# A four-layer chain on eight cores: the side work of layers one to four takes new places among the attention steps

## The chip, the cores and the metric

The program runs on all 8 NeuronCores of one Trainium2 chip, each with its own two of the 16 images and without any exchange between cores. The metric is the device time of the slowest core, in microseconds (us). A core has five engines with a queue each: PE (TensorE), DVE (VectorE), ACT (ScalarE), POOL (GpSimd) and SP (SyncE), which here only starts transfers. Each queue is worked off in order, and the queues meet only through semaphores.

## The reference, cut to what matters

Input and output are (16, 256, 32, 32) in float32. Four layers follow each other:

```python
# layer 1: per channel a 32x32 attention over rows
Q, K, V = Wq x + bq, Wk x + bk, Wv x + bv          # 256 -> 128 channels
y = softmax(Q K^T) V;  x = x + batchnorm(Wr y + br)
# layer 2: multi-head attention over the 1024 pixels, 8 heads of 32 channels
xn = group_norm(x, 32 groups);  q, k, v = w_qkv xn
x = x + w_proj (softmax(q k^T / sqrt(32)) v) + b_proj
# layer 3: linear attention
xn = group_norm(x, 16 groups);  k, v = kv_w xn + kv_b
q = softmax(k, over channels) / 16;  k = softmax(k, over pixels)
o = gelu(group_norm((k v^T) q));  x = xn + out_w o + out_b
# layer 4: filtered leaky ReLU
x = down2(leaky_relu(up2(x), 0.2) * sqrt(2))        # 12-tap separable filters
```

## The kernel before

The scores of layer 2 (8 heads, 1024 x 1024, for each of two images) are most of the work, and the kernel is built round them. An image has 4 **units** (a group of 4 heads and a half of the queries), and a unit has 8 **steps** (128 keys each), so 32 steps. Each step has two **half-steps** (two heads each), numbered 0 to 63 in an image; those of image 0 come first. In a half-step:

- PE makes the scores of two heads (`logits`, L1142), into banks 0 and 1 in turn, and, for a later unit, products whose row maxima are wanted (`max_product`, L1163). After the even half-steps it adds the step before to the result (`values`, L1182).
- ACT takes the exponential of each head (`exponentials`, L975) into one of three buffers `prob`.
- DVE takes the row maxima (`maxima`, L736). They run ahead: 18 half-steps of them (`FIRST_MAXIMA`) lie before the first score, and the last lie at half-step 43 of image 1.
- POOL adds up the probabilities of steps 1 to 6 of a unit, two adds of 128x1024 a step (`add`, L535 and L539). The first of a unit waits until the sums of the unit before have been taken (`sum_mm`).

Everything else is a **side event**, named by what it does and the image: `l0qa.1` is a projection of layer 1, `norm1a.0` and `norm1b.0` the halves of a group norm (DVE takes the statistics, PE averages them, POOL takes the root, DVE and ACT apply it), `q0a.1`, `k0b.1`, `v1b.0` are projections of layer 2, `join` and `rowmax` turn a unit's row maxima into a row of the stacked queries, `sum`, `raw` and `diva` to `divd` divide a unit by its sums, `proj` is the output projection, `kk`, `vv`, `rmax`, `qe`, `qn`, `kmax`, `ksub`, `kexp`, `ctx`, `qT`, `o2`, `gelu` and `z` are layer 3, `wu`, `hu`, `hd` and `wd` are layer 4.

The order is written out by hand in four tables. `FIRST` runs before the row maxima start, `AHEAD` among the 18 half-steps of maxima, `PERIOD` after numbered half-steps of either image, and `TAIL` behind the attention. Every engine goes through the same tables (`walk`) and does its own part of each event, so that a place in a table is a place in up to five queues at once.

```python
for pair in range(2):
    step(b, n, pair)
    for event in PERIOD[b].get(2 * n + pair, ()):
        side(event)
```

`BANK` names the PSUM bank of each product, and `BANK_FREED` what PE waits for before it writes there. The apply of the first norm, which both `norm1b.0` and `norm1b.1` come to, is this instruction of DVE, on channels 0 to 127 (ACT does the other half):

```python
dve.tensor_scalar(dst[:, 0, :], src[:, 0, :], ga[:, n, 0:1], gb[:, n, 0:1], ALU.mult, ALU.add)
```

Of the kernel before, what the change touches and what calls it, by code (L numbers as in the profile page):

```python
# [1567 lines left out]
```

## Time and profile before

| | |
|---|---|
| median of 3 runs | 519.41 us (518.52 to 519.80) |
| the profiled execution, its own time | 519.49 us |
| its span on core 0, the slowest core | 517.7 us |
| outside the span | 1.8 us |
| busy on core 0: PE, DVE, POOL, ACT | 458.4, 338.2, 240.2, 230.5 us |
| spans of the 8 cores | 512.1 to 517.7 us |

The profile is of one execution on the slowest core, and times in it count from the start of the span. A row of the timeline is one instruction or a run of like ones, with start, length, engine and line; in brackets stands how long the engine had been idle and what ended that. PE's matmuls are pipelined, so a busy PE can still be waiting for a part of that time. The granted clock is TensorE's: 1.00 is its upper level, 2.4 GHz, and 0.5 its lower, 1.2 GHz.

### The profile page before, as it was taken

Reading aid. Unit: us, or ns where it says so; the run is one execution under the profiler, and the core shown is the slowest. Engines: PE = TensorE matmul, PEld = TensorE weight load, DVE = VectorE, ACT = ScalarE, POOL = GpSimd, SP = SyncE. Lnnn points to the kernel's source line nnn. Section 1 sums busy time; section 2 is a strip of 40 time slices with the busy share of each in tenths; the row PEclk is TensorE's granted clock in tenths of the full one; section 3 lists DMA queues with packets and bytes.
Section 4 is the critical chain, followed back from the end, with each engine's and each line's share of the span. In section 5 each row is a group of like instructions: output and inputs, shape, how many; then the busy total and the mean of one; then the engine's idle time right before and its main releaser. Section 6 shows DMA issues by size and latency. Waiting matters only on the chain.

```text
span 517.7 us, 7791 instructions; the slowest of 8 cores (512.1 to 517.7 us)
## 1 busy us (share of the span) xinstructions
PE 458.4 (89%) x3096; PEld 237.3 (46%) x3096; DVE 338.2 (65%) x569; ACT 230.5 (45%) x407; POOL 240.2 (46%) x117
## 2 busy tenths in 40 slices
PE   0999694999999299999999999999989998996894
...
PEclk9978696899999699999999999999999999999697
...
DMA packets 10068, 20.20 MB, mean 39 GB/s; under 512 B 2288, under 2 KB 3312, under 8 KB 10032
## 3 DMA queue, kind: packets, MB, share of 16 engines
...
q14 instruction: 12, 0.10, 0.1%
...
## 4 chain that ended last, share of the span: by engine, by line
PE 71%; issue 11%; DVE 10%; DMA 3%; ACT 3%; ACTq 1%; POOLq 0%; POOL 0%; DVEq 0%
PE ps L1115 23%; PE ps L1142 14%; PE ps L1182 12%; PE ps L1163 10%; DVE mxh L736 4%; PE ps L1193 2%; PE ps L1404 2%; DMA ident<-in_ident 2%; PE ps L1393 1%; PE ps L1361 1%; DMA ks<-lo 1%; DVE st L615 1%; ACTq L1104 1%; ACT qe L1093 1%; PE ps L1277 1%
## 5 line engine op out<-in xcount | busy, mean ns | idle before, releaser
L539 POOL TENSOR_TENSOR acc<-acc,prob 128x1024 f32<-128x1024 f32 x80 | 187.1, 2381 | 5.9 <-ACT prob L975 5.7
L736 DVE TENSOR_REDUCE mxh<-ps 128x1 f32<-128x512 f32 x256 | 160.7, 682 | 31.8 <-PE ps L1163 31.5
L975 ACT ACTIVATE prob<-ps 128x512 f32<-128x512 f32 x256 | 139.3, 595 | 93.9 <-PE ps L1142 90.9
L1142 PE MATMUL ps<-qs,ks 97*128 97x512 f32 x256 | 118.7, 475 | 0.5 <-ACT prob L975 0.5
L1163 PE MATMUL ps<-ks,qs 96*128 96x512 f32 x256 | 103.7, 425 | 6.6 <-DMA ks<-lo 4.8
L535 POOL TENSOR_TENSOR acc<-prob 128x1024 f32<-128x1024 f32 x16 | 37.7, 2376 | 95.3 <-ACT prob L975 69.2
L1142 PEld LDWEIGHTS ps<-qs,ks 97*128 97x128 f32 x256 | 47.4, 190 | 73.4 <-ACT prob L975 58.0
L1182 PE MATMUL ps<-prob,vo 128*32 128x512 f32 x512 | 68.2, 604 | 1.0 <-ACT prob L975 0.9
L1163 PEld LDWEIGHTS ps<-ks,qs 96*128 96x128 f32 x256 | 50.6, 199 | 23.5 <-DVE mxh L736 8.0
L548 POOL TENSOR_TENSOR rstd<-gve,minus_half 128x2 f32<-128x2 f32 x6 | 4.2, 701 | 121.0 <-DVE gve L645 121.0
L1115 PE MATMUL ps<-stream,wq 128*128 128x512 f32 x48 | 27.4, 736 | 11.9 <-DMA ident<-in_ident 11.9
L1115 PE MATMUL ps<-xn,wqk 128*128 128x512 f32 x64 | 33.5, 657 | 2.3 <-ACT xn L1024 2.3
L1003 ACT ACTIVATE hi<-ps,vec 128x512 fp32r<-128x512 f32 x16 | 11.0, 688 | 48.1 <-PE ps L1115 48.1
L1044 ACT ACTIVATE u<-ps 128x1024 f32<-128x1024 f32 x16 | 15.8, 1023 | 33.3 <-PE ps L1404 33.2
L1115 PE MATMUL ps<-wkv,xn 128*128 128x256 f32 x128 | 29.6, 383 | 0.9 <-ACT xn L1024 0.9
L1115 PEld LDWEIGHTS ps<-wkv,xn 128*128 128x128 f32 x128 | 23.8, 190 | 7.7 <-issue 4.3
L726 DVE SCALAR_TENSOR_TENSOR lo<-ps,vec,hi 128x512 fp32r<-128x512 f32 x16 | 12.1, 754 | 20.0 <-ACT hi L1003 20.0
L1115 PEld LDWEIGHTS ps<-stream,wq 128*128 128x128 f32 x48 | 11.2, 239 | 25.8 <-issue 13.8
L1115 PE MATMUL ps<-qe,wo 128*128 128x512 f32 x32 | 17.6, 696 | 4.9 <-ACT qe L1093 4.9
L1182 PEld LDWEIGHTS ps<-prob,vo 128*32 128x32 f32 x512 | 10.1, 107 | 23.6 <-issue 21.3
L836 DVE SCALAR_TENSOR_TENSOR k<-ps,b_z,xn 128x512 f32<-128x512 f32 x8 | 5.9, 742 | 21.8 <-PE ps L1115 21.8
L1115 PEld LDWEIGHTS ps<-xn,wqk 128*128 128x128 f32 x64 | 13.5, 215 | 14.7 <-issue 12.5
...
## 6 DMA issues: line engine op xcount, KB each, us to landing
...
```

Of the source, the lines that this page charges most:

```text
L535: pool.tensor_tensor(acc[:, heads, :], prob[:, before, heads, :], prob[:, now, heads, :], ALU.add)\
L539: pool.tensor_tensor(acc[:, heads, :], acc[:, heads, :], prob[:, now, heads, :], ALU.add)\
L726: dve.scalar_tensor_tensor(out=lo1[:, part, at], in0=ps[:, bank, :], scalar=v("b_qk", k), in1=hi1[:, part, at].bitcast(F32), op0=ALU.add, ...
L736: dve.tensor_reduce(mxh[:, k, e:e + 1], ps[:, max_bank(b, at), :], AX_X, ALU.max, negate=True).then_inc(max_ok.sem, 1)
L975: act.activation(prob[:, at % PROBS, h, :], ps[:, k % 2, :], ACT.Exp).then_inc(p_ok.sem, 1)
L1003: act.activation(hi1[:, part, hf * HALF:(hf + 1) * HALF], ps[:, bank, :], ACT.Identity, bias=v("b_qk", k)).then_inc(hi1_ok.sem, 1)
L1044: act.activation(u2[i][:, q // 2, q % 2, :, :].rearrange("p a n -> p (a n)"), both(bank), ACT.Prelu, alpha=SLOPE).then_inc(u2_ok.sem, 1)
L1115: ins = pe.matmul(dst, lhsT, rhs, start=(n == 0), stop=(n == len(pairs) - 1))
L1142: pe.matmul(ps[:, k % 2, :], ks[0:STACK + 1, (u // 2) * Q4 + h, s * P:(s + 1) * P], qs[0:STACK + 1, u, h, :], start=True, stop=True).then_ ...
L1163: pe.matmul(ps[:, max_bank(b, k), :], qs[0:STACK, u, head, (s // 2) * P:(s // 2 + 1) * P], ks[0:STACK, (u // 2) * Q4 + head, e * HALF:(e + ...
L1182: ins = pe.matmul(ps[DH * h:DH * h + DH, 4, :], vo[:, s, (u // 2) * Q4 + h, :], prob[:, (b * STEPS + n) % PROBS, h, :], start=(s == 0), st ...
L1193: ins = pe.matmul(ps[DH * h:DH * h + DH, bank, :], ones[:, :], src[:, h, :], start=start, stop=not start)
```

## The change

No instruction of the computation is added or dropped. The five tables are written anew: the events get another order in `FIRST` and `TAIL`, other half-steps in `PERIOD` and `AHEAD`, most get another bank, and the waits of `BANK_FREED` follow. Some events cross from one table to the next: `y0t.1`, `v0a.0` move from `AHEAD` into `FIRST`, `bias.0` from `FIRST` to half-step 49 of image 0, `wu10.0` leaves half-step 62 of image 1 for `TAIL`, and `diva3.1`, `divb3.1` come from `TAIL` to half-step 62. A few lines of the diff:

```diff
 PERIOD = (
     {
-        23: ("divb0.0", "divc0.0"), 27: ("norm1b.1", "divd0.0", "join2.0", "v1b.0"), 28: ("rowmax2.0",),
+        24: ("divc0.0",), 25: ("divd0.0",), 26: ("v1b.0",), 27: ("norm1b.1", "join2.0"),
...
     {
-        47: ("norm3a.0",), 48: ("norm3b.0", "sum2.1", "gelu.0"), 49: ("z0a.0", "raw2.1", "divc1.1"), 51: ("z0b.0",),
+        47: ("rowmax3.1", "o21a.0", "stats3a.0", "o21b.0"), 49: ("raw2.1", "stats3b.0", "norm3a.0"),
+        50: ("divd1.1", "gelu.0", "sum2.1", "norm3b.0", "z0a.0"), 53: ("z0b.0",), 55: ("diva2.1", "zt0.0", "z1a.0"),
...
 BANK = {
-    "z0b.0": 2, "z1a.0": 5, "z1b.0": 3, "wu00.0": 5, "wu01.0": 2, "hu00.0": 5, "hu01.0": 2, "hu02.0": 5,
+    "z1a.0": 2, "z1b.0": 7, "wu00.0": 2, "wu01.0": 2, "hu00.0": 2, "hu01.0": 6, "hu02.0": 2, "proj0a.1": 5,
```

The change has one line less ahead of the code, so its line numbers are one lower.

**The front, PE.** These are PE's rows in layer 1 before the change, where `stream,wq` are the projections `l0..`, `vT_0,xn` the two halves of the result of image 0 (`av0.0`, `av1.0`), and `qT_0,wr` is `wr0a.0` to `wr1b.0`:

```order
L1115 MATMUL ps<-stream,wq 128x512 x4
L1267 MATMUL ps<-ident 128x1
L1289 MATMUL ps<-vT_0,xn 32x32 x64
L1267 MATMUL ps<-ident 128x1
L1289 MATMUL ps<-vT_0,xn 32x32 x64
L1115 MATMUL ps<-stream,wq 128x512 x6
L1115 MATMUL ps<-qT_0,wr 128x512 x4
L1350 MATMUL ps<-vec,wp 128x1 x4
```

The same place in the change:

```order
L1114 MATMUL ps<-stream,wq 128x512 x2
L1266 MATMUL ps<-ident 128x1
L1288 MATMUL ps<-vT_0,xn 32x32 x64
L1114 MATMUL ps<-stream,wq 128x512 x4
L1266 MATMUL ps<-ident 128x1
L1288 MATMUL ps<-vT_0,xn 32x32 x64
L1114 MATMUL ps<-stream,wq 128x512 x2
L1114 MATMUL ps<-qT_0,wr 128x512 x3
L1114 MATMUL ps<-stream,wq 128x512 x2
L1114 MATMUL ps<-qT_0,wr 128x512
```

Two of the projections of image 1 now lie between the halves of the result, one behind them and one among the `wr`; the products of `bias.0` (L1350) are gone from here.

**The front, DVE.** These are DVE's rows at the first row maxima before the change. `qe<-k_0` is `y0t.1`, `lo` the low part of a stacked projection, `stat` the join of the first unit:

```order
L736 TENSOR_REDUCE mxh<-ps 128x1 x14
L710 STREAM_TRANSPOSE qe<-k_0 128x32x32
L736 TENSOR_REDUCE mxh<-ps 128x1 x2
L726 SCALAR_TENSOR_TENSOR lo<-ps,vec,hi 128x512
L736 TENSOR_REDUCE mxh<-ps 128x1 x4
L726 SCALAR_TENSOR_TENSOR lo<-ps,vec,hi 128x512
```

The same place in the change:

```order
L704 TENSOR_TENSOR k_0<-ps,t_0 128x512 x2
L709 STREAM_TRANSPOSE qe<-k_0 128x32x32
L735 TENSOR_REDUCE mxh<-ps 128x1 x14
L725 SCALAR_TENSOR_TENSOR lo<-ps,vec,hi 128x512
L735 TENSOR_REDUCE mxh<-ps 128x1 x8
L725 SCALAR_TENSOR_TENSOR lo<-ps,vec,hi 128x512
```

The transpose stands ahead of the first maximum, and the first `lo` comes after 14 maxima where it came after 16.

**The second image's norm among the steps, DVE.** These are DVE's rows at half-step 27 of image 0 before the change; `att` is `divd0.0`:

```order
L660 TENSOR_SCALAR ga<-rstd,vec 128x1 x2
L664 TENSOR_SCALAR gb<-gmn,ga,vec 128x1 x2
L671 TENSOR_SCALAR xn<-stream,ga,gb 128x1024
L771 TENSOR_TENSOR att<-att,ps 128x512
L744 TENSOR_REDUCE stat<-mxh 128x16
L736 TENSOR_REDUCE mxh<-ps 128x1 x2
```

The same place in the change:

```order
L770 TENSOR_TENSOR att<-att,ps 128x512
L735 TENSOR_REDUCE mxh<-ps 128x1 x4
L659 TENSOR_SCALAR ga<-rstd,vec 128x1 x2
L663 TENSOR_SCALAR gb<-gmn,ga,vec 128x1 x2
L670 TENSOR_SCALAR xn<-stream,ga,gb 128x1024
L743 TENSOR_REDUCE stat<-mxh 128x16
```

`att` has left the place between the apply and the join; the apply itself stays at half-step 27.

**The tail, ACT.** These are ACT's rows in layer 3 of image 1 before the change. `qe,qsum` is `qe0.1` or `qe1.1` (4 rows each), `v_1` are the evacuations `vv`, `k_1<-k_1` is `kexp`, and `qe<-qe,qrec` is `qn0.1` and `qn1.1`:

```order
L1078 ACTIVATE qe,qsum<-k_1,rmx 128x256 x4
L1016 ACTIVATE v_1<-ps 128x2x256 x2
L1078 ACTIVATE qe,qsum<-k_1,rmx 128x256 x4
L1016 ACTIVATE v_1<-ps 128x2x256
L1083 ACTIVATE k_1<-k_1 128x1024
L1016 ACTIVATE v_1<-ps 128x2x256
L1083 ACTIVATE k_1<-k_1 128x1024
L1030 ACTIVATE qe<-qe,qrec 128x256 x8
```

The same place in the change:

```order
L1077 ACTIVATE qe,qsum<-k_1,rmx 128x256 x8
L1015 ACTIVATE v_1<-ps 128x2x256
L1029 ACTIVATE qe<-qe,qrec 128x256 x4
L1015 ACTIVATE v_1<-ps 128x2x256
L1029 ACTIVATE qe<-qe,qrec 128x256 x4
L1015 ACTIVATE v_1<-ps 128x2x256
L1082 ACTIVATE k_1<-k_1 128x1024
L1015 ACTIVATE v_1<-ps 128x2x256
L1082 ACTIVATE k_1<-k_1 128x1024
```

Both halves of `qn` now stand ahead of the last two evacuations and of both exponentials `kexp`.

**The tail, DVE.** DVE's rows at the same place before the change, with `rmx` for `rmax0.1` and `rmax1.1`, `cmx` for `kmax0.1` and `kmax1.1`, `cmc` for `kmaxT.1` and `k_1<-k_1,ps` for `ksub`:

```order
L807 TENSOR_REDUCE rmx<-k_1 128x4
L793 TENSOR_TENSOR k_1<-ps,rowc 128x512 x2
L800 TENSOR_REDUCE cmx<-k_1 128x128 x2
L807 TENSOR_REDUCE rmx<-k_1 128x4
L811 TENSOR_REDUCE cmc<-ps 128x2
L818 TENSOR_TENSOR k_1<-k_1,ps 128x1024 x2
```

And in the change:

```order
L806 TENSOR_REDUCE rmx<-k_1 128x4
L792 TENSOR_TENSOR k_1<-ps,rowc 128x512 x2
L806 TENSOR_REDUCE rmx<-k_1 128x4
L799 TENSOR_REDUCE cmx<-k_1 128x128 x2
L822 RECIPROCAL qrec<-qsum 128x8
L810 TENSOR_REDUCE cmc<-ps 128x2
L817 TENSOR_TENSOR k_1<-k_1,ps 128x1024 x2
```

The second `rmx` and the reciprocal of `qn0.1` now stand ahead of `cmc`.

## Rows read from the trace of the kernel before

**Rows 1.** The page: busy tenths of PE and its granted clock, 40 slices.

```profile
PE   0999694999999299999999999999989998996894
PEclk9978696899999699999999999999999999999697
```

**Rows 2.** Busy time by stage: window, PE, PEld, DVE, ACT, POOL, PEclk.

```profile
12.00:87.00 75.00, 61.63 (x1126) 36.64 (x1126) 39.53 (x73) 14.36 (x19) 5.01 (x9) 0.82 0.30 78
87.00:109.00 22.00, 20.57 (x74) 13.47 (x74) 21.58 (x35) 3.25 (x5) 0.00 (x0) 0.84 0.27 63
230.00:290.00 60.00, 60.00 (x291) 28.12 (x290) 44.40 (x76) 33.80 (x63) 53.90 (x24) 1.00 0.23 53
```

**Rows 3.** Timeline of DVE and PE round the norm of image 1.

```profile
167.13 10.44 DVE L671 TENSOR_SCALAR xn<-stream,ga,gb 128x1024 f32<-128x1024 f32 x1 [0.31 <-PE ps L1115]
177.49 0.68 DVE L771 TENSOR_TENSOR att<-att,ps 128x512 f32<-128x512 f32 x1
178.40 0.37 PE L1173 MATMUL ps<-ident,stat 128*16 128x128 f32 x1 [9.44 <-DVE stat L744]
```

**Rows 4.** Timeline of POOL in unit 1 of image 0.

```profile
150.72 4.73 POOL L535 TENSOR_TENSOR acc<-prob 128x1024 f32<-128x1024 f32 x2 [3.52 <-PE ps L1193]
...
156.10 20.91 POOL L539 TENSOR_TENSOR acc<-acc,prob 128x1024 f32<-128x1024 f32 x9
180.77 2.35 POOL L539 TENSOR_TENSOR acc<-acc,prob 128x1024 f32<-128x1024 f32 x1 [3.76 <-ACT prob L975]
```

**Rows 5.** Line L671, all four of it: shortest, median, longest in ns.

```profile
L671 DVE TENSOR_SCALAR xn<-stream,ga,gb x4: 812/815/10435, 62.7 to 437.8; 128x1024 f32<-128x1024 f32 x4
```

**Rows 6.** Timeline of the front, layer 1 to the first stack.

```profile
43.53 2.04 DVE L710 STREAM_TRANSPOSE qT<-xn 128x1024 f32<-128x1024 f32 x1
50.11 3.67 PE L1115 MATMUL ps<-qT,wr 128*128 128x512 f32 x8 [0.37 <-issue]
53.62 0.95 PE L1350 MATMUL ps<-vec,wp 128*128 128x1 f32 x8
58.88 0.56 PE L1128 MATMUL ps<-mv,avg 128*128 128x4 f32 x2 [2.12 <-DVE mv L632]
64.11 8.68 PE L1115 MATMUL ps<-xn,wqk 128*128 128x512 f32 x16 [2.27 <-ACT xn L1024]
```

**Rows 7.** DVE's transpose among the first row maxima.

```profile
94.00 2.15 DVE L710 STREAM_TRANSPOSE qe<-k 128x1024 f32<-128x1024 f32 x1
```

**Rows 8.** The chain, on PE: values of steps, and side work between.

```profile
184.46 1.00 PE ps L1182 x8
187.79 1.00 PE ps L1182 x8
189.91 1.72 PE ps L1115 x4
192.58 0.99 PE ps L1182 x8
```

**Rows 9.** The layer-3 norm of image 0, PE timeline.

```profile
379.52 0.36 PE L1128 MATMUL ps<-mv,avg 128*128 128x4 f32 x2 [0.75 <-DVE mv L632]
385.24 1.96 PE L1115 MATMUL ps<-qe,wo 128*128 128x512 f32 x4 [1.42 <-ACT qe L1093]
```

**Rows 10.** PE at the first keys of layer 3, image 1.

```profile
439.19 1.10 PE L1115 MATMUL ps<-wkv,xn 128*128 128x256 f32 x4 [0.95 <-ACT xn L1024]
```

**Rows 11.** DVE and ACT by line, 439.19 to 466 us.

```profile
L807 DVE TENSOR_REDUCE rmx<-k 128x4 f32<-128x1024 f32 x2 | 2.4, 1218 | 0.0
L1030 ACT ACTIVATE qe<-qe,qrec 128x256 f32<-128x256 f32 x8 | 3.3, 495 | 1.0 <-DVE qrec L823 1.0
```

**Rows 12.** PE at the context product of layer 3, image 1.

```profile
456.27 5.46 PE L1361 MATMUL ps<-v,k 128*128 128x257 f32 x24 [0.36 <-ACT v L1016]
```

**Rows 13.** POOL at the second norm of image 0.

```profile
299.23 0.70 POOL L548 TENSOR_TENSOR rstd<-gve,minus_half 128x2 f32<-128x2 f32 x1 [6.97 <-DVE gve L645]
304.63 4.68 POOL L535 TENSOR_TENSOR acc<-prob 128x1024 f32<-128x1024 f32 x2 [4.70 <-PE ps L1193]
```

More of the change, by code:

```diff
@@ L69 @@
 FIRST = (
[6 rows of a table removed]
[6 rows of a table added]
 )
 AHEAD = {
-    6: ("y0t.1",), 7: ("q1a.0",), 9: ("q1b.0", "v0a.0"), 13: ("k1a.0",), 15: ("join0.0", "v0b.0"),
-    16: ("rowmax0.0", "k1b.0"), 17: ("wr0a.1",),
+    6: ("q1a.0",), 10: ("q1b.0",), 13: ("k1a.0",), 15: ("v0b.0", "join0.0"), 16: ("rowmax0.0", "k1b.0", "wr0a.1"),
 }
@@ L1204, in _ @@
-                "corr1.1": [(l0_sb, 1, 6)], "q0a.0": [(gn_v[0], 0, 6)], "q0b.0": [(sub0, 1, 2)],
-                "k0a.0": [(lo1_ok, 0, 1)], "k0b.0": [(lo1_ok, 0, 2)], "av0.1": [(lo1_ok, 0, 3)],
-                "av1.1": [(lo1_ok, 0, 4)], "q1a.0": [(y0_ok, 1, 1)], "q1b.0": [(y0_ok, 1, 2)],
-                "v0a.0": [(lo1_ok, 0, 5)], "k1a.0": [(v1_ok, 0, 1)], "v0b.0": [(lo1_ok, 0, 6)],
-                "rowmax0.0": [(lo1_ok, 0, 7)], "k1b.0": [(v1_ok, 0, 2)], "wr0a.1": [(row_ok, 0, 1)],
-                "v1a.0": [(lo1_ok, 0, 8)], "wr0b.1": [(res0, 1, 1)], "wr1a.1": [(v1_ok, 0, 3)],
@@ L1210, in _ @@
-                "rowmax1.0": [(res0, 1, 2)], "wr1b.1": [(res0, 1, 3)], "sum0.0": [(row_ok, 0, 2)],
-                "norm1a.1": [(res0, 1, 4)], "v1b.0": [(gn_v[0], 1, 6)], "rowmax2.0": [(att_ok, 0, 1)],
-                "q0a.1": [(v1_ok, 0, 4)], "q0b.1": [(row_ok, 0, 3)], "sum1.0": [(lo1_ok, 1, 1)],
-                "v0a.1": [(lo1_ok, 1, 2)], "k0a.1": [(v1_ok, 1, 1)], "k0b.1": [(lo1_ok, 1, 3)],
-                "v0b.1": [(lo1_ok, 1, 4)], "rowmax3.0": [(v1_ok, 1, 2)], "q1a.1": [(row_ok, 0, 4)],
@@ L1247, in _ @@
[L1247 to L1248 removed]
+                "corr1.0": [(l0_sb, 0, 1)], "l0qb.1": [(l0_sb, 0, 2)], "av0.0": [(l0_sb, 0, 3)],
+                "l0ka.1": [(l0_sb, 0, 4)], "l0kb.1": [(l0_sb, 0, 5)], "av1.0": [(l0_sb, 0, 6)],
+                "l0va.1": [(sub0, 0, 1)], "wr0a.0": [(sub0, 0, 2)], "wr0b.0": [(l0_sb, 1, 1)],
+                "wr1a.0": [(l0_sb, 1, 2)], "l0vb.1": [(y0_ok, 0, 1)], "wr1b.0": [(l0_sb, 1, 3)],
@@ new lines, in _ @@
+                "corr0.1": [(l0_sb, 1, 4)], "norm1a.0": [(y0_ok, 0, 2)], "corr1.1": [(l0_sb, 1, 5)],
+                "q0a.0": [(res0, 0, 2)], "q0b.0": [(sub0, 1, 2)], "k0a.0": [(lo1_ok, 0, 1)],
+                "k0b.0": [(lo1_ok, 0, 2)], "av0.1": [(lo1_ok, 0, 3)], "av1.1": [(lo1_ok, 0, 4)],
+                "v0a.0": [(y0_ok, 1, 1)], "q1a.0": [(y0_ok, 1, 2)], "q1b.0": [(v1_ok, 0, 1)],
+                "k1a.0": [(lo1_ok, 0, 5)], "v0b.0": [(lo1_ok, 0, 6)], "rowmax0.0": [(lo1_ok, 0, 7)],
+                "k1b.0": [(v1_ok, 0, 2)], "wr0a.1": [(row_ok, 0, 1)], "wr0b.1": [(lo1_ok, 0, 8)],
@@ new lines, in _ @@
+                "wr1a.1": [(res0, 1, 1)], "v1a.0": [(res0, 1, 2)], "wr1b.1": [(res0, 1, 3)],
+                "rowmax1.0": [(v1_ok, 0, 3)], "sum0.0": [(res0, 1, 4)], "norm1a.1": [(row_ok, 0, 2)],
+                "v1b.0": [(gn_v[0], 1, 6)], "rowmax2.0": [(att_ok, 0, 1)], "q0a.1": [(v1_ok, 0, 4)],
+                "q0b.1": [(row_ok, 0, 3)], "sum1.0": [(lo1_ok, 1, 1)], "k0a.1": [(lo1_ok, 1, 2)],
+                "k0b.1": [(lo1_ok, 1, 3)], "v0a.1": [(lo1_ok, 1, 4)], "rowmax3.0": [(v1_ok, 1, 1)],
+                "v0b.1": [(row_ok, 0, 4)], "bias.0": [(v1_ok, 1, 2)], "sum2.0": [(bias_ok, 0, 1)],
@@ new lines, in _ @@
+                "rowmax0.1": [(att_ok, 0, 2)], "q1a.1": [(row_ok, 1, 1)], "q1b.1": [(att_ok, 0, 3)],
+                "k1a.1": [(lo1_ok, 1, 5)], "sum3.0": [(lo1_ok, 1, 6)], "k1b.1": [(lo1_ok, 1, 7)],
+                "proj0a.0": [(lo1_ok, 1, 8)], "proj1a.0": [(att_ok, 0, 4)], "proj0b.0": [(x2_ok, 0, 1)],
+                "rowmax1.1": [(x2_ok, 0, 2)], "proj1b.0": [(x2_ok, 0, 3)], "v1a.1": [(row_ok, 1, 2)],
+                "norm2a.0": [(x2_ok, 0, 4)], "sum0.1": [(v1_ok, 1, 3)], "kk0.0": [(gn_v[1], 0, 5)],
@@ new lines, in _ @@
+                "kk1.0": [(k_ok, 0, 1)], "kk2.0": [(k_ok, 0, 2)], "kk3.0": [(k_ok, 0, 3)], "vv0.0": [(k_ok, 0, 4)],
+                "rowmax2.1": [(v_ok, 0, 1)], "vv1.0": [(row_ok, 1, 3)], "v1b.1": [(att_ok, 1, 1)],
+                "kmaxT.0": [(v_ok, 0, 2)], "vv2.0": [(v1_ok, 1, 4)], "vv3.0": [(cmc_ok, 0, 1)],
+                "sum1.1": [(v_ok, 0, 3)], "kmaxS.0": [(v_ok, 0, 4)], "ctx0a.0": [(ksub, 0, 2)],
+                "ctx1a.0": [(max_ok, 1, 128)], "qT1a.0": [(ctx_ok, 0, 1)], "o20a.0": [(qc_ok, 0, 1)],
@@ new lines, in _ @@
+                "qT1b.0": [(qc_ok, 0, 2)], "o20b.0": [(ctx_ok, 0, 2)], "rowmax3.1": [(qc_ok, 0, 3)],
+                "o21a.0": [(o2_ok, 0, 1)], "o21b.0": [(qc_ok, 0, 4)], "norm3a.0": [(o2_ok, 0, 2)],
+                "sum2.1": [(row_ok, 1, 4)], "z0a.0": [(o2_ok, 0, 3)], "z0b.0": [(o2_ok, 0, 4)],
+                "z1a.0": [(gn_v[2], 0, 5)], "z1b.0": [(att_ok, 1, 2)], "wu00.0": [(zs_ok, 0, 3)],
+                "wu01.0": [(u1_ok, 0, 1)], "hu00.0": [(u1_ok, 0, 2)], "hu01.0": [(att_ok, 1, 3)],
+                "hu02.0": [(u2_ok, 0, 1)], "hd00.0": [(u2_ok, 0, 2)], "sum3.1": [(u2_ok, 0, 3)],
@@ new lines, in _ @@
+                "hu03.0": [(p_ok, 1, 128)], "wu10.0": [(raw_ok, 1, 4), (x2_ok, 1, 1)], "hd01.0": [(u2_ok, 0, 4)],
+                "wu11.0": [(d1_ok, 0, 2)], "proj0b.1": [(u1_ok, 0, 3)], "hu10.0": [(x2_ok, 1, 2)],
+                "hu11.0": [(d1_ok, 0, 4)], "hu12.0": [(u1_ok, 0, 4)], "norm2a.1": [(x2_ok, 1, 3)],
+                "hu13.0": [(u2_ok, 0, 5)], "wd0.0": [(u2_ok, 0, 6)], "hd10.0": [(u2_ok, 0, 7)],
+                "kk0.1": [(x2_ok, 1, 4)], "kk1.1": [(gn_v[1], 1, 5)], "kk2.1": [(o3_ok, 0, 1)],
```

52 lines of the change are left out of this document (13 added, 39 removed), and 103 rows, old and new, of tables (BANK, FIRST, PERIOD, TAIL).

## The prediction, on record before the changed kernel ran

> **What bounds the kernel now.** I read the page's slices first. PE is busy at 0.9 or more in nearly all of them; there is one gap in the middle, with the clock low behind it, and the rest of what is not full lies at the start and at the end [rows 1]. The busy time by stage says the same: in 230 to 290 us, steps of attention, PE is busy 60.00 of 60.00 us at the granted clock 1.00, while DVE has 44.40, POOL 53.90 and ACT 33.80 [rows 2]. So in the middle PE's queue is the time, and moving an event from one half-step to another is worth only what it changes in PE's waits. Two stages are otherwise: the front to 87 us, where PE waits for chains through DVE, ACT and POOL, and 87 to 109 us, where DVE is busy 21.58 of 22.00 with row maxima [rows 2].
>
> The timeline of the middle shows the gap. DVE's apply of image 1's norm starts at 167.13 and takes 10.44 us; the other three of the same form take about 0.815 [rows 3, 5]. `divd0.0` (0.68) and the join come behind it, and PE stands 9.44 us for the join [rows 3]. In that time POOL runs its adds without a gap, from 150.72 to 177.01; when its queue is dry at 177.01 the apply ends too, 0.5 us later [rows 4, 3]. That is how I read this row: DVE is kept out of its operands for as long as POOL's adds follow each other, and gets through when POOL has run out of probabilities. 156.10 and 20.91 us for 9 adds is 2.32 us for one; the apply waited through four of them.
>
> The Trainium skill ("SBUF — State Buffer", section "Who interferes with whom") calls the port pair that DVE and GpSimd share an exclusive lock, held while an instruction runs. Taken one instruction at a time the apply would have ended within 2.35 + 0.82 us; the trace shows 10.44, so here the lock passes from add to add. By the row the stall stays as long as POOL's adds surround the apply; by the one-instruction reading it would be a chance event that a shift of half a step could remove (a rival below).
>
> **The change, part by part.** The sum is made on the profiled execution, 519.49 us, which is 0.08 above the median of 519.41.
>
> 1. Layer 1. `y0t.0`, the transpose of the result of image 0, ends at 45.57, but PE starts `wr0a.0` only at 50.11, since projections of image 1 come first [rows 6]. In the change two of them lie ahead, between the halves of the result, and two (`flipk.1`, `flipv.1`) behind the first `wr`. So `wr` can start at about 46.2 (0.6 for the evacuation that I allow), 3.9 earlier. The chain from there to the first projection of layer 2 at 64.11 was 14.0 us, of which PE waited 2.12 for the statistics and 2.27 for the applied norm [rows 6]. The projections of image 1 now in it add 1.9 (half of the 3.67 that eight such products take), so 46.2 + 15.9 = 62.1, or 2.0 less. A soft-max step of image 1 now ahead of the first low part on DVE gives back some 0.5: **-1.5**. Bounds: -3 (all of the start's gain but 1), and +1, as a wait that moves may move a stretch of low clock.
> 2. `y0t.1`, 2.15 us on DVE, stood in the stretch where DVE is the bound [rows 7, 2]; now it stands ahead of the first maximum, where DVE waits for PE. But it also filled a part of DVE's wait for `q1a`, about 1 us of which comes free: **-1.0** (0 to -2.15). `v0a.0` goes into a wait for a transfer, at nothing; uncovered it is at most 1.8 (four products of the eight that take 3.67 [rows 6]).
> 3. The apply of `norm1b.1` stays at half-step 27 behind the same adds, so the long instruction stays. Only `divd0.0` (0.68 [rows 3]) is no longer between it and the join: **-0.6** (0 to -0.7).
> 4. `bias.0`, 0.95 us of PE, stood right before a wait of 2.12 and cost nothing [rows 6]. At half-step 49 it stands among PE's back-to-back work: **+0.95**, sure within 0.1.
> 5. The gaps. The chain shows values at 184.46 and 187.79, a step of 3.33 us, and 4.79 for the step that has a product of 1.72 between its half-steps [rows 8]. So that side work costs 1.46: 0.26 of it lies in a wait for the exponentials which is there anyway. Behind the values (even half-steps) nothing is hidden, since PE works on there. By the tables 29 odd gaps had side work, now 26: 3 x 0.26 = **+0.8** (0 to +0.8).
> 6. Layer 3 of image 0. PE waits 0.75 for the statistics and 1.42 for the gelu ahead of `z0a.0` [rows 9]. In the change one half-step less of scores lies in that chain; I take half of the wait of 1.42 as what a half-step of scores covers there: **+0.75** (+0.5 to +1.3).
> 7. The handover to the tail. `wu10.0` leaves the period, but the second half of the statistics of image 1 is behind the other one: **+0.1** (-1 to +1, one such product group either way).
> 8. The tail of image 1. The first keys of layer 3 come at 439.19, the context product at 456.27: 17.08 us [rows 10, 12]. In between DVE takes two column maxima and two `rmax` of 1.22; the second `rmax` now lies ahead of the column maxima, which `kmaxT` waits for. On ACT both `qn`, 8 x 0.41 = 3.3 us in all, now lie ahead of the last evacuations and of both `kexp` [rows 11], and the context product waits for just these. Before, ACT did them while PE was on the context product. Of 1.2 + 3.3 us some 2.1 reach the context product, as ACT had 1.0 us of waiting there [rows 11] and DVE's 1.2 partly lies beside the 3.3: 17.08 to 19.2. With a little more behind it: **+2.4** (+1.5 to +2.6).
> 9. The order at the end of layer 4, where the last rows follow each other's evacuations: **+0.15** (0 to +0.5).
>
> Sum: -1.5 - 1.0 - 0.6 + 0.95 + 0.8 + 0.75 + 0.1 + 2.4 + 0.15 = +2.05; 519.49 + 2.05 = 521.5, which I give as **521.4** on the median. The sums of the bounds are 515 and 527.
>
> **Rivals.**
> *The front gives more, the tail takes less* (0.25). The front's terms at -3 and -1.5 and the tail's at +1.5 with the gaps at +0.3 give about 518.2, and down to 516. For it: the front's wait is idle time that a different order can really fill, while PE in the tail had work between; against it: two waits of 2.1 and 2.3 us follow each other in the front [rows 6], so an earlier start may only lengthen them.
> *The stall goes* (0.08): the apply meets a POOL without work, or only one add of 2.35. Then 8 to 10 us go, with the low clock behind it: 521.4 - 10 = 511. For it speaks that POOL ran dry at 177.01 and again stood 3.76 us before 180.77 [rows 4], so some 10 us later the apply would go through. Against it: the tables leave the apply at half-step 27, POOL's twelve adds begin when the previous sums are taken, and 11 of them take 26 us from 150.72 whatever the order.
> *A second such stall*, slower (0.10). In the change `norm2b.0` stands at half-step 17 beside `sum0.1`, which lets POOL begin; before, POOL had 4.70 us between the root (299.23, 0.70) and its first add, and the apply (0.82) went through there [rows 13, 5]. If the sums come before the apply, DVE is kept out until POOL is dry, at least through the two adds of 4.68: 521.4 + 4.7 = 526. It decides if the first add starts less than about 1.5 us after the root; as the add also needs the exponentials of two steps, I think it does not.
> *The clock* (0.07). If a stretch at the lower clock, 0.5, moves with the waits, it is worth 1 to 4 us either way (the slices show it in the front, behind the gap and in the tail [rows 1]): 517.5 or 525.
>
> **How the numbers follow.** The main case has 0.50 and its own range 518.5 to 524. A difference of 0.3%, 1.56 us, is what a measurement of this kernel tells from none. Of the main case I put 0.17 within 0.3% and 0.33 above it; of the first rival 0.10 faster and 0.15 the same; the stall's end 0.08 faster; the second stall 0.10 slower; the clock 0.04 faster, 0.03 slower. Together: faster 0.22, same 0.32, slower 0.46. The range 516.0 to 525.5 takes in the main case, the first rival and the clock, and leaves out the stall's end and most of the second stall.
>
> **What the profile of the change would show.** One row of the apply's line (now L670) of about 10 us at half-step 27, with a wait of PE for `stat` behind it, the other three at 0.82. In the front, the `wr` products at about 46 and the first projection of layer 2 at about 62; the transpose ahead of the first maximum, and the join of the first unit some 2.5 us earlier. A wait of PE ahead of `z0a.0` of about 2 us. In the tail 19.2 us from the first keys to the context product, with about 1.5 us of waiting ahead of it. I am wrong if the long apply is short or comes twice, if the front gains less than 1 or more than 4, or if the context product comes as soon after the keys as before.

## The result: 0.7% slower

The change takes 522.76 us (median of 7 runs, 521.25 to 525.47), the kernel before 519.68 us beside it: ratio 1.007, interval 1.0042 to 1.0097. The profiled execution took 522.13 us. Its slowest core is core 5, and the spans of the eight cores are 516.7 to 520.3 us. Their mean granted clock is 0.950 to 0.963, where before it was 0.940 to 0.949: the change is slower although its clock is higher.

The page, against [rows 1]: the gap in the middle is there as before, and the rest is as full.

```profile
PE   1989588889999399999999999999979998987794
PEclk9979686989999699999999999999999999999798
```

The stages, against [rows 2] (window, busy PE, PEld, DVE, ACT, POOL, PEclk, DMA):

```profile
12.00:87.00 75.00, 62.08 (x1139) 38.50 (x1137) 42.40 (x74) 14.72 (x20) 4.22 (x8) 0.82 0.27 71
87.00:109.00 22.00, 19.20 (x60) 9.94 (x59) 20.43 (x36) 2.66 (x4) 0.00 (x0) 0.94 0.31 72
230.00:290.00 60.00, 59.68 (x274) 26.86 (x270) 45.50 (x77) 33.15 (x61) 53.35 (x23) 1.00 0.23 53
```

The timeline at half-step 27 of image 0, against [rows 3, 4]. DVE's apply is long again, POOL's adds run over it, and PE waits for the join:

```profile
168.58 8.69 DVE L670 TENSOR_SCALAR xn<-stream,ga,gb 128x1024 f32<-128x1024 f32 x1
177.19 0.17 DVE L743 TENSOR_REDUCE stat<-mxh 128x16 fp32r<-128x32 f32 x1
...
162.81 13.90 POOL L538 TENSOR_TENSOR acc<-acc,prob 128x1024 f32<-128x1024 f32 x6
...
177.51 0.37 PE L1172 MATMUL ps<-ident,stat 128*16 128x128 f32 x1 [8.10 <-DVE stat L743]
```

POOL ends at 176.71 and the apply 0.56 us later. In [rows 3, 4] the two ends are 177.01 and 177.57, again 0.56 apart, and on all eight cores of both traces it is 0.55 or 0.56. The four rows of the line, against [rows 5], are 811, 814 and 8689 ns (shortest, median, longest): one long one, not two.

The front, against [rows 6], with PE's own rows and two of DVE's:

```profile
46.36 2.81 PE L1114 MATMUL ps<-qT,wr 128*128 128x512 f32 x6 [1.22 <-DVE qT L709]
...
57.34 0.56 PE L1127 MATMUL ps<-mv,avg 128*128 128x4 f32 x2 [3.33 <-DVE mv L631]
...
62.26 3.94 PE L1114 MATMUL ps<-xn,wqk 128*128 128x512 f32 x5 [1.97 <-ACT xn L1023]
```

```profile
81.18 2.04 DVE L709 STREAM_TRANSPOSE qe<-k 128x1024 f32<-128x1024 f32 x1
84.52 8.51 DVE L735 TENSOR_REDUCE mxh<-ps 128x1 f32<-128x512 f32 x14 [1.30 <-PE ps L1162]
```

Start and length are what the prediction said: `wr` at 46.36, the chain behind it 15.90 us, the first projection at 62.26, and the transpose ahead of the maxima. What was wrong is the other side of the difference. These are the same rows in the trace of before, on core 1:

```profile
45.62 3.67 PE L1115 MATMUL ps<-qT,wr 128*128 128x512 f32 x8 [0.65 <-issue]
...
59.34 2.05 PE L1115 MATMUL ps<-xn,wqk 128*128 128x512 f32 x2 [2.27 <-ACT xn L1024]
```

Core 0, from which [rows 6] come, had started `wr` at 50.11. The difference goes with the clock: from 30 to 40 us core 0 had a granted clock of 0.69 and core 1 one of 0.85. Over the eight cores `wr` starts at 45.6 to 50.1 before (median 48.9) and at 44.9 to 48.8 in the change (median 46.4), and the medians of the first projection are 62.5 and 62.3. The start gains 2.5 us, and the longer chain takes 2.3 of it back.

What does come earlier lies behind the first projection: in the medians the first row maximum comes 0.7 us earlier, and the join of the first unit, with the transpose gone from among the maxima, 2.5 us (107.9 and 105.4). That is the 2.5 us of the forecast, but the first exponential follows only 1.8 us earlier.

Layer 3, against [rows 9, 10, 12]. First the wait for the gelu ahead of `z0a.0`, then the first keys of image 1 and the context product:

```profile
389.83 1.95 PE L1114 MATMUL ps<-qe,wo 128*128 128x512 f32 x4 [2.09 <-ACT qe L1092]
...
441.32 12.32 PE L1114 MATMUL ps<-wkv,xn 128*128 128x256 f32 x56 [0.94 <-ACT xn L1023]
454.18 0.44 PE L1334 MATMUL ps<-ident,cmx 128*128 128x128 f32 x2 [0.53 <-DVE cmx L799]
...
460.21 1.98 PE L1360 MATMUL ps<-v,k 128*128 128x257 f32 x8 [1.36 <-ACT v L1015]
```

The wait for the gelu is 2.09, where it was 1.42. From the first keys to the context product it is 18.89 us, where it was 17.08, with 1.36 of waiting for ACT and waits of 0.53 and 0.61 for the column maxima.

**Where the time went.** One number for a whole kernel hides moves of both signs, so I cut each trace in three: up to the first exponential of layer 2, from there to the start of the last of the 256, and the rest to the end of the span. The numbers are medians over the eight cores of the profiled execution, and differences are taken before rounding. The table has the experiments too.

| us | first exponential | first to last | last to the end |
|---|---|---|---|
| before | 112.0 | 304.3 | 99.2 |
| the change | 110.3 | 307.2 | 101.4 |
| front_only (6 cores) | 110.5 | 304.6 | 99.8 |
| tail_back | 109.9 | 307.4 | 100.9 |
| bias_back | 110.4 | 308.3 | 102.5 |
| first_image | 111.8 | 308.1 | 98.3 |
| z_later (6 cores) | 109.2 | 306.2 | 102.1 |
| odd_gaps (4 cores) | 110.5 | 305.7 | 102.4 |
| with_sum | 112.2 | 293.2 | 99.3 |
| act_apply | 112.0 | 294.3 | 98.9 |
| front_act | 111.1 | 295.0 | 99.1 |
| after_act | 110.0 | 301.4 | 102.5 |
| best (6 cores) | 111.2 | 298.6 | 99.5 |

The change wins 1.8 us in the front and loses 2.8 in the steps and 2.2 behind them.

In some executions, of the kernel before too, the cores of one die show a lower clock and take some per cent longer; times are compared without these executions, and where a profile has such a die, only its undisturbed cores are read, as many as the table says.

### The profile page after: what moved, and what is told of

Read it like the earlier page. It is cut to its first block, busy times and chain, and to the rows that moved or that the text cites. A ratio compares the mean times of both kernels' runs of the same rounds, so it can differ in the third digit from the quotient of the medians.

```text
span 520.3 us, 7791 instructions; the slowest of 8 cores (516.7 to 520.3 us)
## 1 busy us (share of the span) xinstructions
PE 458.1 (88%) x3096; PEld 234.8 (45%) x3096; DVE 336.4 (65%) x569; ACT 230.0 (44%) x407; POOL 240.1 (46%) x117
## 4 chain that ended last, share of the span: by engine, by line
PE 69%; DVE 13%; issue 12%; ACT 3%; DMA 2%; POOL 0%; ACTq 0%; POOLq 0%; DVEq 0%
PE ps L1114 22%; PE ps L1141 14%; PE ps L1181 12%; PE ps L1162 10%; DVE mxh L735 5%; PE ps L1192 2%; PE ps L1403 2%; DMA ident<-in_ident 2%; PE ps L1288 2%; DVE st L614 1%; PE ps L1360 1%; PE ps L1392 1%; DVE k L855 1%; PE ps L1413 1%; ACT qe L1092 1%
## 5 line engine op out<-in xcount | busy, mean ns | idle before, releaser
L1162 PEld LDWEIGHTS ps<-ks,qs 96*128 96x128 f32 x256 | 49.0, 192 | 22.0 <-DVE mxh L735 12.6
L1114 PE MATMUL ps<-xn,wqk 128*128 128x512 f32 x64 | 35.2, 687 | 2.0 <-ACT xn L1023 2.0
L1114 PE MATMUL ps<-stream,wq 128*128 128x512 f32 x48 | 25.0, 672 | 11.0 <-DMA ident<-in_ident 11.0
L1181 PEld LDWEIGHTS ps<-prob,vo 128*32 128x32 f32 x512 | 10.1, 107 | 23.6 <-issue 20.8
L1114 PEld LDWEIGHTS ps<-stream,wq 128*128 128x128 f32 x48 | 9.9, 214 | 22.1 <-DMA ident<-in_ident 11.0
```

The costliest lines, as they stand in the source:

```text
L1114: ins = pe.matmul(dst, lhsT, rhs, start=(n == 0), stop=(n == len(pairs) - 1))
L1162: pe.matmul(ps[:, max_bank(b, k), :], qs[0:STACK, u, head, (s // 2) * P:(s // 2 + 1) * P], ks[0:STACK, (u // 2) * Q4 + head, e * HALF:(e + ...
L1181: ins = pe.matmul(ps[DH * h:DH * h + DH, 4, :], vo[:, s, (u // 2) * Q4 + h, :], prob[:, (b * STEPS + n) % PROBS, h, :], start=(s == 0), st ...
```

## The experiments

**The parts of the change by themselves.** `front_only` is the kernel before with the changed `FIRST` and `AHEAD`, `bias.0` left in the front:

```diff
 FIRST = (
-    "flipq.0", "flipk.0", "flipv.0", "l0qa.0", "soft0a.0", "l0qb.0", "soft0b.0", "l0ka.0", "l0kb.0", "soft2a.0",
+    "flipq.0", "l0qa.0", "flipk.0", "flipv.0", "soft0a.0", "l0qb.0", "soft0b.0", "soft2a.0", "l0ka.0",
...
 AHEAD = {
-    6: ("y0t.1",), 7: ("q1a.0",), 9: ("q1b.0", "v0a.0"), 13: ("k1a.0",), 15: ("join0.0", "v0b.0"),
+    6: ("q1a.0",),
+    10: ("q1b.0",),
```

> The kernel before, with FIRST and AHEAD of the change (bias.0 stays in FIRST), PERIOD and TAIL as before. The prediction's terms 1 and 2 say 2.5 us less than before, 517.2. The two traces side by side say otherwise: on the median of the eight cores the first exponential comes 1.8 us earlier, but by half-step 18 only 0.6 of it is left, since DVE's row maxima are still the bound in the first half-steps. By that theory the front gives 0.6 to 1.0: 518.7 to 519.1. If it gives 2 or more, the loss lies elsewhere in the steps.

Measured: 519.54 against 519.85, ratio 0.9993 (0.9973 to 1.0013): 0.4 us less, not to be told from nothing, and by the interval no more than 1.4. So terms 1 and 2, 2.5 together, were too good. The first exponential is 1.5 us earlier, but the first unit's steps take 31.0 us instead of 30.4: behind the first exponential PE now waits for DVE's maxima, once in `front_only` (0.58 to 0.63 us on the six cores; the row is core 2's) and twice in the change, where in the trace of before no wait of 0.3 us or more stands between 110 and 122 us.

```profile
110.20 0.50 PE L1217 MATMUL ps<-ks,qs 96*128 96x512 f32 x1 [0.58 <-DVE mxh L790]
```

```profile
112.55 0.50 PE L1162 MATMUL ps<-ks,qs 96*128 96x512 f32 x1 [0.69 <-DVE mxh L735]
115.60 0.50 PE L1162 MATMUL ps<-ks,qs 96*128 96x512 f32 x1 [0.53 <-DVE mxh L735]
```

These waits are not the whole of it. The steps together are only 0.3 us longer than before, so about 1.2 of the 1.5 should have been left, and where that goes is not shown. Behind the last exponential, where the two kernels are the same, the cores of the kernel before alone take anything from 98.2 to 100.5 us, and a microsecond is easily lost there.

`tail_back` is the change with all of `TAIL` behind `hd10.0` as before:

```diff
-    "wd0.0", "hd10.0", "qe0.1", "kk0.1", "kk1.1", "rmax0.1", "kk2.1", "kk3.1", "rmax1.1", "qe1.1", "vv0.1", "kmax0.1",
-    "kmax1.1", "qn0.1", "vv1.1", "qn1.1", "vv2.1", "kmaxT.1", "ksub0.1", "kmaxS.1", "kexp0.1", "ksub1.1", "hd11.0",
+    "norm2b.1", "hu13.0", "wd0.0", "hd10.0", "kk0.1", "kk1.1", "rmax0.1", "qe0.1", "kk2.1",
+    "kk3.1", "kmax0.1", "vv0.1", "vv1.1", "qe1.1", "vv2.1", "kmax1.1", "rmax1.1", "kmaxT.1",
+    "ksub0.1", "kmaxS.1", "kexp0.1", "vv3.1", "ksub1.1", "hd11.0", "ctx0a.1", "kexp1.1", "qn0.1",
```

> The change, with the part of TAIL behind hd10.0 (layer 3 and 4 of image 1) in the order and, but for a renaming, the banks of before. Terms 8 and 9 say 2.55 less than the change (520.2). The traces say that from the first keys of layer 3 to the last product the median core takes 73.4 us where it took 71.9: 1.5 less, 521.2. Rival: the change of order in the tail costs nothing and the 1.5 are a stretch of low clock that moved: no difference, 522.7.

Measured: 522.17, ratio to before 1.0042 (1.0025 to 1.0058). Against the 1.0070 of the change that is 0.28% or 1.45 us, near the 1.5 of the theory; the two intervals meet, so the size is from the traces: from the first keys to the start of the last products the median core takes 71.8 us before, 72.0 here and 73.4 in the change. To the end of the span only 0.6 of it shows, since the last 16 products ran at a granted clock of 0.5 and took 1.96 us instead of 1.09 on five of the eight cores of `tail_back`, on three of the kernel before and on none of the change. The rest of the loss behind the steps is the handover, last exponential to first keys: 21.9 before, 22.5 in both others.

With the front at -0.4 and the tail at +1.45, what is left for the steps and the handover is 1.0042 less 0.9993 of the kernel before: 2.5 us, uncertain by more than 1 us, as the two intervals say.

**The stall.** First its cause. `other_form` writes DVE's apply with two tensors as input, `with_sum` with one and a sum beside it (its output is not the reference's, so only its time is read):

```diff
-                dve.tensor_scalar(dst[:, 0, :], src[:, 0, :], ga[:, n, 0:1], gb[:, n, 0:1],
-                                  ALU.mult, ALU.add).then_inc(ok.sem, 1)
+                dve.scalar_tensor_tensor(out=dst[:, 0, :], in0=src[:, 0, :], scalar=ga[:, n, 0:1],
+                                         in1=gb[:, n, 0:1].to_broadcast([P, N]), op0=ALU.mult,
+                                         op1=ALU.add).then_inc(ok.sem, 1)
```

```diff
-                                  ALU.mult, ALU.add).then_inc(ok.sem, 1)
+                                  ALU.mult, ALU.add, accum_out=spare[:, 0:1]).then_inc(ok.sem, 1)
```

> The kernel before, where DVE's apply of the norm (two scalars, one tensor) is written as scalar_tensor_tensor with the bias as a broadcast tensor: the same values, in 1.1 us or so instead of 0.82. Theory 1: what shuts DVE out while POOL adds is this form of instruction alone (DVE's other instructions on SBUF, such as a tensor_reduce of 1.21 us at 320.82, run beside POOL's adds at their usual time), so the 10.4 us become 1.1 and the kernel takes 8 to 10 less than before: 510 to 512. Theory 2: any long DVE instruction that reads and writes SBUF waits for POOL: the stall stays, 519.7.

> The kernel before, where DVE's apply of the norm is the same tensor_scalar, but also writes the sum of its output to a spare column (what that changes in the result is of no matter here: only its time is read, and the output may be wrong). It has one input in SBUF and, by the theory, works with one pair of ports instead of two. Theory 1 (what shuts DVE out is its use of the ports that it shares with POOL, which the plain tensor_scalar and the scalar_tensor_tensor with two inputs both need): the apply takes 1.1 to 1.4 us beside POOL's adds, and the time falls by 8 to 10, to 510 to 512. Theory 2 (any instruction of this size that writes SBUF waits until POOL is dry): about 10 us again, 519.7.

`other_form`: 520.17 against 519.85, ratio 1.0026 (0.9999 to 1.0054). The stall stayed. DVE's and POOL's rows of its timeline:

```profile
175.99 9.12 DVE L671 SCALAR_TENSOR_TENSOR xn<-stream,ga,gb 128x1024 f32<-128x1024 f32 x1 [0.71 <-PE ps L1116]
...
163.13 20.89 POOL L539 TENSOR_TENSOR acc<-acc,prob 128x1024 f32<-128x1024 f32 x9
```

It ended 1.1 us after POOL's last add, about the length of one undisturbed apply of that form (1.28). These rows are of core 0; over the eight cores the apply took 9.1 to 11.0 us and ended 1.08 or 1.09 us after POOL's last add. `with_sum`: 509.83 against 519.3, ratio 0.9813 (0.9788 to 0.9837). The apply is short, PE waits 0.37 where it waited 9.44, and POOL adds on beside it:

```profile
159.67 21.08 POOL L539 TENSOR_TENSOR acc<-acc,prob 128x1024 f32<-128x1024 f32 x9
...
168.41 1.34 DVE L671 TENSOR_SCALAR_CACHE_REDUCE xn<-stream,ga,gb 128x1024 f32<-128x1024 f32 x1 [0.32 <-PE ps L1115]
...
170.60 0.27 PE L1173 MATMUL ps<-ident,stat 128*16 128x128 f32 x1 [0.37 <-DVE stat L744]
```

So theory 1 of `with_sum` holds. Of the two theories of `other_form` neither does: the first was wrong on the form with two inputs, and the second, which had the stall stay, was right on that time but wrong on the reason, as `with_sum` also writes SBUF and is not held. The Trainium skill ("SBUF — State Buffer", "Who interferes with whom") draws the same line: a DVE instruction in a two-port mode or with two inputs in SBUF meets GpSimd's port, one with a single input outside these modes does not. The trace agrees with 9.12 and 10.44 us against 1.34. Where the page has the lock held for one instruction, the traces of before, of the change and of `other_form` have DVE waiting through three adds and more, until POOL had no add left to do; there the measurement decides.

`act_apply` takes the instruction off DVE, for image 1's norm alone:

```diff
-                    if i:
-
-                        dve.wait_ge(v1_mm.sem, v1_mm(i - 1, 4))
-                    apply_norm(0, xn1, stream[i], xn1_ok)
+                    if i == 0:
+                        apply_norm(0, xn1, stream[i], xn1_ok)
...
+                for half in ((0, 1) if n == 0 and i else (1,)):
+                    act.activation(dst[:, half, :], src[:, half, :], ACT.Identity, scale=ga[:, n, half:half + 1],
+                                   bias=gb[:, n, half:half + 1]).then_inc(ok.sem, 1)
```

> The kernel before, with DVE's half of the apply of image 1's norm (only this one) given to ACT, which does the other half in 1.24 us. Theory: the wait of 9.44 us at 178.40 goes, but ACT's exponentials come 1.24 us later once, so PE waits some 1 to 2 us there; the clock does not fall behind it. 8 to 10 less: 510 to 512. Rival: POOL was behind too, and PE then waits for POOL's sums or for the buffer of probabilities that POOL has not read: the time given back is less than 4, 516 to 518.

> As act_apply, with FIRST and AHEAD of the change in addition. The front gave 0.4 us by itself; if the two do not meet, 0 to 1 less than act_apply.

`act_apply`: ratio 0.9805 (0.9775 to 0.9834), its fastest runs 508.9 to 509.8. First to last exponential is 10.1 us shorter. The wait of 9.44 is gone for one of 1.36 (PE for an exponential behind ACT's two applies), and the clock stays up: from 172 to 176 and 176 to 180 us it is 1.00, where on core 0 of the kernel before it was 0.59 and 0.50. These are the two stretches, of `act_apply` and then of before:

```profile
172.00:176.00 4.00, 4.00 (x19) 1.71 (x17) 2.41 (x4) 2.41 (x5) 4.00 (x2) 1.00 0.00 0
176.00:180.00 4.00, 4.00 (x19) 1.93 (x20) 3.14 (x6) 2.99 (x6) 2.79 (x2) 1.00 0.00 0
```

```profile
172.00:176.00 4.00, 0.00 (x0) 0.00 (x0) 4.00 (x1) 0.00 (x0) 4.00 (x3) 0.59 0.00 0
176.00:180.00 4.00, 1.60 (x5) 1.34 (x6) 3.97 (x7) 0.60 (x1) 1.01 (x1) 0.50 0.00 0
```

`front_act`, with the front of the change in addition, is the fastest kernel of the study: 508.34 us, ratio 0.9786 (0.976 to 0.9811), 2.1% under the kernel before. Its interval overlaps that of `act_apply`, and the table shows the front once more: the first exponential comes 0.9 us earlier, 0.7 of it is gone again eight half-steps later, and the three parts of the two kernels add up to the same 505.2 us.

`after_act` is the same edit on the change.

> The change, with ACT doing both halves of the apply of image 1's norm. If the long wait of DVE and the loss of the change have nothing to do with each other, it takes 9 to 10 less than the change, 512 to 513.5, and stays 3 to 4 above front_act (508.3). If part of the change's loss was in how its steps meet the stall, it comes within 2 of front_act.

Its profiled execution took 518.13 us, and there is no interval. The median span over its eight cores is 513.3 us, against 518.9 of the change and 505.3 of `front_act`. So the edit gives 5.6 there and not 9 to 10, and the expectation was wrong in both halves.

Aligned at the first exponential, the edit is worth 8.3 us on every core up to half-step 50 of image 1, where in the kernel before it was worth 10.1. A part of the difference is that the stall was the shorter one in the change, 8.10 for 9.44; another is that `q0a.1` and `q0b.1` stand right behind the apply there, and PE waits for ACT (the first row, of core 4). The rest is lost at `z0a.0`: on six of the eight cores the clock has fallen behind PE's wait, the four products take 2.37 to 3.04 us instead of 1.95 (the second row), and of the 8.3 us only 5.7 to 7.0 are left at the last exponential. Cores 6 and 7 (the third row is core 6's) have the same wait, keep the clock and keep all of the 8.3.

```profile
169.14 3.67 PE L1113 MATMUL ps<-xn,wqk 128*128 128x512 f32 x8 [1.47 <-ACT xn L1022]
...
379.50 2.56 PE L1113 MATMUL ps<-qe,wo 128*128 128x512 f32 x4 [2.09 <-ACT qe L1091]
```

```profile
378.12 1.96 PE L1113 MATMUL ps<-qe,wo 128*128 128x512 f32 x4 [2.09 <-ACT qe L1091]
```

**The steps.** `first_image` is the kernel before with the half-steps of image 0 as in the change.

```diff
-        23: ("divb0.0", "divc0.0"), 27: ("norm1b.1", "divd0.0", "join2.0", "v1b.0"), 28: ("rowmax2.0",),
+        25: ("divd0.0",),
+        26: ("v1b.0",),
+        27: ("norm1b.1", "join2.0"),
+        28: ("rowmax2.0", "q0a.1", "q0b.1"),
```

> The kernel before, with the half-steps of image 0 as in the change (bias.0 stays in FIRST, and q1b.1 and k1a.1 move to half-steps 0 and 1 of image 1 as in the change). The change loses some 2.5 us in the steps. By the gaps between the exponentials of the two traces, some 1.5 to 2 of it beside bias.0 is lost by half-step 51 of image 0, and 1 to 1.5 in image 1: then this kernel takes 1.5 to 2 more than before. Term 5 of the prediction says 0.3 to 0.8 for it. If the loss is all in image 1, no difference.

Its runs spread from 521.18 to 528.8 us (ratio 1.0145, 1.0093 to 1.0197), too wide for a size; in the profile the stretch from first to last exponential is 3.8 us longer than before. Image 0's places cost more than the 1.5 to 2 of the theory, more than the 0.3 to 0.8 of term 5, and more than the whole middle of the change.

Aligned at the first exponential, `first_image` stays within 0.1 us of the change up to half-step 28, so the change pays for the same places. The two part behind the stall: `q0a.1` and `q0b.1` follow it in both, and there `first_image` loses 0.8 more in the median, as its clock stays at 0.5 for longer. These are PE's rows on core 4, of `first_image` and then of the change:

```profile
178.86 6.42 PE L1172 MATMUL ps<-xn,wqk 128*128 128x512 f32 x8
```

```profile
175.51 5.50 PE L1114 MATMUL ps<-xn,wqk 128*128 128x512 f32 x8
```

The same eight products take 3.67 us in `after_act`, where no stall is ahead of them. `bias.0` takes 0.6 of the difference back, and by the last exponential image 1's places in the change win another 0.6. Why image 0's places cost 3 us and more is not shown.

`bias_back` puts `bias.0` back into the front, and `z_later` puts `z0a.0` one half-step later:

```diff
-        49: ("bias.0", "divb1.0"), 50: ("sum2.0", "divc1.0"), 51: ("divd1.0",), 55: ("diva2.0",), 56: ("divb2.0",),
+        49: ("divb1.0",),
```

```diff
-        50: ("divd1.1", "gelu.0", "sum2.1", "norm3b.0", "z0a.0"), 53: ("z0b.0",), 55: ("diva2.1", "zt0.0", "z1a.0"),
+        50: ("divd1.1", "gelu.0", "sum2.1", "norm3b.0"), 51: ("z0a.0",), 53: ("z0b.0",), 55: ("diva2.1", "zt0.0", "z1a.0"),
```

> The change, with bias.0 put back into FIRST behind stats1a.0. Term 4 says that its 0.95 us of PE then lie in a wait for statistics again: 0.95 less than the change, 521.8. Rival: the wait it stood in is another one in the changed front, and it costs as much there: no difference.

> The change, with z0a.0 one half-step later (51 instead of 50), behind one half-step more of scores. PE's wait for the gelu, 2.09 us in the change, was 1.42 before it: term 6 says that 0.7 of it goes here and the time falls by 0.5 to 0.7 against the change. Rival: the clock decides, as in bias_back, and the time moves by 1 to 2 either way.

`bias_back`: ratio to before 1.0097 (1.0072 to 1.0122). The 0.95 us that it should have won against the 1.0070 of the change are not there; that it is slower than the change, as its ratio and its trace have it, is within the two intervals. Counted from the first exponential, its half-step 50 comes 0.6 us earlier, which is what `bias.0` costs there (the term had 0.95). It stays so up to half-step 50 of image 1. There, on six of the eight cores, the next exponential comes 1.7 us later in one jump. These are PE's rows at `z0a.0` on core 7, in the change and in `bias_back`:

```profile
388.10 1.95 PE L1114 MATMUL ps<-qe,wo 128*128 128x512 f32 x4 [2.09 <-ACT qe L1092]
389.49 1.03 PE L1141 MATMUL ps<-qs,ks 97*128 97x512 f32 x2
```

```profile
387.85 3.50 PE L1170 MATMUL ps<-qe,wo 128*128 128x512 f32 x4 [2.10 <-ACT qe L1148]
390.36 1.60 PE L1197 MATMUL ps<-qs,ks 97*128 97x512 f32 x2
```

The wait ahead is the same 2.1 us, and the same four products take 1.95 or 3.50. The granted clock from 389 to 392 us is 1.00 in the one and 0.58 in the other, with the lower level at 0.5 in it. So what `bias_back` loses in the steps comes from the clock.

Nor is it the place of `bias.0` that decides on the clock. Cores 4 and 6 of `bias_back` have the same wait, take 1.95 us like the change, and go from first to last exponential in 306.4 us, 0.8 less than it. And `tail_back`, which has the tables of the change up to this point, has two cores on which the clock fell; this is its core 5:

```profile
388.76 3.62 PE L1170 MATMUL ps<-qe,wo 128*128 128x512 f32 x4 [2.09 <-ACT qe L1148]
```

What goes with it is the wait. Where PE's wait ahead of `z0a.0` is 2.09 us (the change, `tail_back`, `bias_back`, `after_act`, `odd_gaps`), the clock had fallen on 14 of the 36 undisturbed cores. Where it is 1.43 us (the kernel before and seven of the other runs), it had on none of 64.

`z_later`: PE's wait at `z0a.0` is 1.43 us again instead of 2.09, and on the undisturbed cores first to last exponential takes 306.2 us instead of 307.2. Term 6 (0.75) is of the right size in what it counts, the wait; it did not count the risk for the clock that comes with the longer wait. Its ratio (1.0121, 1.004 to 1.0202) is too wide to see 0.7 us in.

`odd_gaps` moves four products from even to odd half-steps:

```diff
-        24: ("divc0.0",), 25: ("divd0.0",), 26: ("v1b.0",), 27: ("norm1b.1", "join2.0"),
-        28: ("rowmax2.0", "q0a.1", "q0b.1"), 32: ("raw1.0",), 33: ("sum1.0", "k0a.1"), 37: ("k0b.1",),
+        24: ("divc0.0",), 25: ("divd0.0", "v1b.0"), 27: ("norm1b.1", "join2.0"),
+        28: ("rowmax2.0",), 29: ("q0a.1",), 31: ("q0b.1",), 32: ("raw1.0",), 33: ("sum1.0", "k0a.1"), 37: ("k0b.1",),
```

> The change, with four of its products moved from even half-steps to odd ones: v1b.0 from 26 to 25, q0a.1 from 28 to 29, q0b.1 from 28 to 31, q1a.1 from 62 to 61 (rowmax0.1 from 61 to 60). Term 5 says that each finds 0.26 to 0.28 us of PE's wait for the exponentials there, and the row of the stacked maxima gives 0.3 more: 1.1 to 1.4 less than the change. Rival: image 0's loss comes from the pile of DVE's and ACT's work beside them and not from the gaps: no difference.

On the four undisturbed cores first to last exponential takes 305.7 us, 1.5 less than in the change: term 5's mechanism and size (0.27 for each of four, 0.3 for the maxima's row). But the tail takes 1.0 more, and the span is the same 518.9. The 16 products from `z0a.1` on take 9.77 us on core 6, after a wait of 3.23, and 8.96 on core 5 of the change, after one of 3.98. From 480 to 500 us the granted clock of core 6 is 0.78 here and 0.83 in the change: the clock once more.

`best` makes five moves of the same kind on `front_act`, `z0a.0` to half-step 50 among them:

```diff
-        49: ("z0a.0", "raw2.1", "divc1.1"),
+        49: ("raw2.1", "divc1.1"),
+        50: ("z0a.0",),
```

> front_act with five small moves by the same rule: kk1.0 and vv1.0 to odd half-steps (23, 25), rowmax1.0 and rowmax1.1 to an even one (12), z0a.0 to 50. By the gaps 0.27 each for the first two, 0.3 each for the rows of maxima, 0.7 for z0a.0: 1.5 to 2 less than front_act, 506.5. If the clock takes it back, 508 to 509.

It failed: ratio to before 0.9929 (0.9881 to 0.9977), where `front_act` had 0.9786. With no die at the lower clock it takes 513.3 to 515.1 us, `front_act` 508.0 to 509.2. Up to half-step 28 of image 1 it is 0.2 ahead, and at 51 it loses 4.1 to 4.5 us at once on three of the six cores and about 3 on the others. PE's rows there on core 4:

```profile
374.73 1.28 PE L1198 MATMUL ps<-qs,ks 97*128 97x512 f32 x2 [3.25 <-ACT prob L1030]
377.81 3.54 PE L1171 MATMUL ps<-qe,wo 128*128 128x512 f32 x4
```

With `z0a.0` moved behind the scores, the scores themselves wait for ACT, which has the gelu (2.37 us, between two table loads of 1.28) ahead of the exponential: one wait of 3.25 us, and the clock is at 0.50 from 377 to 380 us.

## Why the prediction came close, and where it was wrong

The time (521.4 for 522.8) and the sign were right, and the long apply, the chain of 15.9 us, the join 2.5 us earlier and the wait at `z0a.0` came as told. That the sum came so close is in part luck: one step failed outright, and others were mis-sized with both signs.

- **Terms 1 and 2, the front: -2.5 forecast, -0.4 measured.** The step "2.0 less" took its base from core 0, which had met a low clock there; on the median core the earlier start (2.5) is eaten by the longer chain (2.3), so that term 1 is 0.1 there and not 1.5. Term 2 gave more than its 1.0, with the join 2.5 us earlier. What failed for both is the step from the join to the whole time: the first exponential gains 1.5 in `front_only`, part of it is given back, since DVE's maxima bound the first unit's steps too, and 0.4 (at most 1.4) reaches the end. A gain of less than 1 in the front was one of the prediction's own signs of being wrong.
- **Term 3, the stall: it stayed.** The wait was 9.44 and is 8.10 on the slowest cores, 1.3 less where 0.6 was forecast. The reading that DVE waits for POOL to run dry held in the traces of before, of the change and of `other_form`.
- **Terms 3 to 7, the steps and the handover: +2.0 forecast, +2.5 measured.** `bias.0` costs 0.6 and not 0.95, the gelu's wait is right, and the handover of term 7 costs 0.6 and not 0.1. The gaps of term 5 hold for the four moves of `odd_gaps` (1.5), but image 0's places cost 3.8 in `first_image`, so this sum came out near without being understood.
- **Terms 8 and 9, the tail: +2.55 forecast, 1.45 measured.** The context product is 1.8 later (forecast 2.1), but what follows it gives 0.2 back by the start of the last products.

The misses in the front (+2.1), the steps (+0.5) and the tail (-1.1) partly cancelled. The rival of a second stall did not come: the other three applies take 0.81 us, and POOL's first add begins 3.48 us after the root in the trace of the change. The rival of the clock was too small at 0.07: it decided 0.8 to 2.6 us at a time in `bias_back`, `odd_gaps` and `after_act`, and came on top of a wait in `best`. What stays open is why image 0's places cost as much as they do.
